# Batch 0 of attention prepared in the tail of expert layer one, the other batches' statistics taken inside attention, and a new GpSimd order behind the lists

## Chip, core and metric

The kernel runs on one core of one Trainium2 chip. The metric is the device time of one launch in microseconds. An engine is one of PE (TensorE), DVE (VectorE), ACT (ScalarE), POOL (GpSimd) and SP (SyncE, which here only issues DMAs).

## What is computed

Three layers are applied in turn to x of 8 batches x 512 rows x 128 channels: expert layer one, attention, expert layer two.

```python
x = x + 0.5 * ffn(layernorm(x))      # 8 experts, top 2, capacity 640 rows each, plus a shared expert
x = x + attn(layernorm(x))           # 16 heads of 8 channels, 4 key/value heads, causal
x = x + 0.5 * ffn(layernorm(x))
# attn: q, k, v = x @ w_qkv.T (ternary weights); rms_norm(q), rms_norm(k); rotary embedding;
#       q * gain; softmax(q k^T / sqrt(8), causal) v; rms_norm(y) @ w_proj.T (ternary weights)
```

## The kernel before

`x` stays on chip as 32 tiles of 128 rows x 128 channels. A batch is 4 tiles (`TPB`). `build` emits `ffn(0)`, `attention()`, `ffn(1)`, each as a block with one hand-written instruction stream per engine. Engines meet at the end of a block, and inside one they are tied by semaphores only.

**An expert layer** is 16 sections of 8 units (`SEG`), 128 units (`UNITS`) in all: six chunks of the shared expert, the eight routed experts e = 0 to 7, and the two last chunks. In a unit n, PE computes gate and up (`gate_up(n)`), ACT the silu, DVE the product h (`hidden(n)`), and PE three units later the down projection (`down`). PE may start `gate_up(n)` when `hidden(n-2)` is done. Each matmul of a routed expert is three, with operands split into a high and a low part. POOL makes the low parts of two of an expert's three weights (`split_low(e)`, two instructions), after ACT has made the high parts (`high_weights`). The first unit of expert e >= 2 waits for them.

POOL also gathers the rows of each expert by indirect DMA (`gather_rows(e)`, 5 DMAs), once the lists of rows are made, and scatters the weighted results (`put_rows(e)`, 5 DMAs). PE turns the gathered rows of expert e around in the section before (`turn_rows(e)`, in the sixth unit of the section). DVE weights the result of an expert (`receive`, L807), and for e >= 2 it must wait until the scatter of e - 2 has left the same buffer. POOL's order behind the lists is written out by hand.

In the last units DVE adds the routed rows, chunk by chunk (`add_routed(c)`, two adds, in unit 121 + c), adds the last shared chunk (`receive(15)`), and in layer one it measures every tile again for the next layernorm (`remeasure(c)`, four `bn_stats`), chunks 0 to 5 between the adds and chunks 6 and 7 at the end.

**Attention** starts on DVE with `join_stats`, seven small instructions that make means and variances out of the measurements, for batch 0 and then for the others; POOL makes 1/sqrt by a power (L1205, L1207), DVE normalises batch 0 (`norm_x`), PE turns it (L1446), ACT copies it, PE projects it (L1455), ACT copies q, k, v. POOL squares them (L1234), DVE sums the squares (L1376), ACT takes logarithm and exponential (`norm`, each with an automatic table load), POOL refines (L189 to L192) and scales (L1241), and DVE rotates (L1170 and on). POOL then stacks k (`stack_k`), PE turns k (L1472) and q, and the maxima of the scores begin: PE L1487, DVE L1397, one unit of two PSUM banks ahead. Keys are copied into zeroed tiles (`kt`, L1370).

Later batches go through the same steps beside the scores, masks and values of earlier ones. The place of every job in every engine's stream comes from a table of numbers (`PREPARE`, `WHEN`, and offsets for each engine in `turns`), and each engine runs its stream strictly in order. POOL normalises batches 1 to 7 (L1224). After a batch's projection DVE adds it to x and measures it (`add_out`).

**Expert layer two** begins with `join_stats` for tiles 0 to 7, POOL's power (L369), DVE's `shift(0)` (L583) and `norm(0)` (L597 on DVE, L472 on ACT).

## Time and profile before

| | |
|---|---|
| median of 3 runs | 1024.89 us (1024.83 to 1028.32) |
| time of the profiled execution | 1023.69 us |
| its span, first to last instruction | 1021.7 us |
| PE busy | 918.0 us |
| expert layer one, attention, expert layer two | from 0, 302.6 and 734.1 us of the span |

The span is 2.0 us shorter than the execution's own time, and that execution is 1.2 us below the median. Times in rows are us from the start of the span. The figure in square brackets at a row's end is how long the engine had been idle before, and what released it. PEclk is the clock granted to TensorE as a share of full speed (2.4 GHz), 0.5 being 1.2 GHz.

### The profile page before, as it was taken

To read this page: it belongs to the slowest core of one execution; us is meant where nothing else is said; L and a number is where in the kernel's file an instruction comes from. 1 tells how busy PE (TensorE), PEld (TensorE's weight loads), DVE (VectorE), ACT (ScalarE), POOL (GpSimd) and SP (SyncE) were. 2 spreads that over 40 slices of the span, in tenths; PEclk is the share of its full clock that TensorE was granted. 3 is DMA by queue.
4 is the path that set the end of the run, shared out by engine and by line. 5 is a ranking of instruction groups with operands and counts; after the bars stand their busy time and mean duration, and the time that the engine had idled before them with its cause. 6 is when DMAs were issued, how large, how long until landed. Compare 5 with 4: busy or idle time off the path is not lost. (4 is left out here: it accounts for less than half of the span.)

```text
span 1021.7 us, 16131 instructions
## 1 busy us (share of the span) xinstructions
PE 918.0 (90%) x5419; PEld 680.6 (67%) x5419; DVE 679.2 (66%) x1993; ACT 569.5 (56%) x970; POOL 482.8 (47%) x572
## 2 busy tenths in 40 slices
PE   3999999899963798989899999899599999989998
PEld 2677779899831465656565655555367777989985
DVE  5446667787694767777776777775244574678767
ACT  3553237576513277686767676665445422657752
POOL 2380047768415346464545464523336302777760
PEclk9999999999995699999999999999789999989999
DMA  8152112331240000000000000000132320223218
GB/s 250 42 174 53 35 26 52 94 91 47 75 121 0 2 1 2 2 2 2 1 2 2 1 2 2 2 3 2 30 95 89 107 68 14 52 67 98 66 42 249
DMA packets 79889, 52.76 MB, mean 52 GB/s; under 512 B 13376, under 2 KB 72512, under 8 KB 79808
## 3 DMA queue, kind: packets, MB, share of 16 engines
q1 hardware_dynamic: 73216, 39.81, 13.4%
q0 software_dynamic: 5120, 10.82, 3.8%
q10 hardware_dynamic: 1472, 1.12, 0.4%
q8 instruction: 43, 0.70, 0.3%
q14 instruction: 38, 0.31, 0.1%
HBM read 31.28 MB, written 20.19 MB: 50 GB/s over the span
## 5 line engine op out<-in xcount | busy, mean ns | idle before, releaser
L1397 DVE CUSTOM_DVE_ANT_0 a_unread<-ps,a_causal 128x128 bf16<-128x128 f32 (+3 forms) x512 | 231.3, 488 | 100.1 <-PE ps L1487 97.6
L494 ACT ACTIVATE silu<-ps 128x512 f32<-128x512 f32 (+1 forms) x256 | 132.6, 518 | 253.1 <-PE ps L950 252.5
L785 DVE TENSOR_TENSOR h<-ps,silu 128x512 f32<-128x512 f32 (+1 forms) x256 | 150.8, 589 | 168.5 <-ACT silu L494 163.4
L1339 ACT ACTIVATE a_pm<-ps 128x1024 f32<-128x1024 f32 x160 | 164.1, 1026 | 52.2 <-PE ps L1506 49.9
L1487 PE MATMUL ps<-a_kt,a_qt 128*128 128x128 f32 (+3 forms) x512 | 162.7, 377 | 10.9 <-DVE a_negm L1397 7.8
L1268 POOL TENSOR_SCALAR_AFFINE_SELECT a_pm<-a_pm 128x512 f32<-128x512 f32 (+1 forms) x160 | 89.1, 564 | 133.2 <-ACT a_pm L1339 133.2
L400 POOL DMA_INDIRECT first<-xn_rows,gidx x80 | 85.8, 1073 | 140.2 <-DVE gidx L743 117.0
L1487 PEld LDWEIGHTS ps<-a_kt,a_qt 128*128 128x128 f32 x512 | 86.7, 195 | 86.0 <-DVE a_negm L1397 62.7
L1506 PE MATMUL ps<-a_qt,a_kt 128*128 128x128 f32 (+3 forms) x512 | 112.8, 332 | 3.1 <-DMA a_qt<-a_nmt 3.1
L792 DVE TENSOR_TENSOR h_lo<-h,h_hi 128x320 fp32r<-128x320 f32 (+1 forms) x162 | 100.5, 620 | 0.0
L420 POOL DMA_INDIRECT routed_rows<-second,sidx x80 | 82.5, 1031 | 36.4 <-issue 22.3
L1520 PE MATMUL ps<-a_pm,a_v 128*32 128x512 f32 (+3 forms) x1024 | 94.8, 444 | 0.0
L501 ACT CAST h_hi<-h 128x320 fp32r<-128x320 f32 (+1 forms) x184 | 92.2, 501 | 3.7 <-DVE h L785 3.7
L1506 PEld LDWEIGHTS ps<-a_qt,a_kt 128*128 128x128 f32 x512 | 80.4, 190 | 12.0 <-DMA a_qt<-a_nmt 5.8
L950 PE MATMUL ps<-xgthi,whi 128*128 128x320 f32 x256 | 81.8, 320 | 6.3 <-POOL wlo L410 6.3
L950 PE MATMUL ps<-xt_hi,sg_hi 128*128 128x512 f32 x128 | 74.1, 579 | 7.1 <-DVE su_lo L610 3.5
L950 PE MATMUL ps<-xgtlo,whi 128*128 128x320 f32 x256 | 80.3, 314 | 0.0
L950 PE MATMUL ps<-xgthi,wlo 128*128 128x320 f32 x256 | 80.1, 313 | 0.0
L977 PE MATMUL ps<-h,sd_f 128*128 128x512 f32 x144 | 73.6, 599 | 1.2 <-DVE h L785 1.2
L950 PEld LDWEIGHTS ps<-xgthi,whi 128*128 128x128 f32 x256 | 49.4, 193 | 7.2 <-POOL wlo L410 6.8
L950 PE MATMUL ps<-xt_hi,sg_lo 128*128 128x512 f32 x128 | 51.7, 404 | 0.0
L950 PE MATMUL ps<-xt_hi,su_hi 128*128 128x512 f32 x128 | 51.7, 404 | 0.0
(237 smaller groups left out, 1798.7 us busy)
## 6 DMA issues: line engine op xcount, KB each, us to landing
routed_rows<-zero SPq DMA_DIRECT2D x16, 512.0 KB, 5.6
first<-routed_rows SPq DMA_DIRECT2D x20, 256.0 KB, 5.0
xn_rows<-xn SPq DMA_DIRECT2D x16, 256.0 KB, 2.4
wraw<-rg SPq DMA_DIRECT2D x16, 256.0 KB, 2.9
wraw<-ru SPq DMA_DIRECT2D x16, 256.0 KB, 3.2
wraw<-rd SPq DMA_DIRECT2D x16, 256.0 KB, 4.0
wraw<-routed_rows SPq DMA_DIRECT2D x12, 256.0 KB, 4.5
x<-x_in SPq DMA_DIRECT2D x4, 512.0 KB, 9.4
```

The costliest lines, as they stand in the source:

```text
L400: pool.indirect_dma_start(out=xg[:, j, :], out_offset=None, in_=xn_dram, in_offset=bass.IndirectOffsetOnAxis(gidx[:, j:j + 1], 0), bounds_ ...
L494: act.activation(s_[:, n % 2, 0:width(n)], ps[:, 2 * (n % 2), 0:width(n)], ACT.Silu).then_inc(S["silu_made"], 1)
L501: act.copy(hs[0][:, at % SPLITS, 0:width(n)], h_[:, n % SPLITS, 0:width(n)]).then_inc(S["h_hi"], 1)
L785: dve.tensor_tensor(h_[:, n % SPLITS, 0:w], ps[:, 2 * (n % 2) + 1, 0:w], s_[:, n % 2, 0:w], ALU.mult)\
L792: dve.tensor_tensor(hs[1][:, q, 0:w], h_[:, r, 0:w], hs[0][:, q, 0:w], ALU.subtract).then_inc(S["lo_by_dve"], 1)
L950: mm = pe.matmul(ps[:, 2 * (n % 2) + bank, 0:width(n)], w[a], rhs[b], start=(j == 0), stop=(j == len(parts) - 1))
L1268: pool.affine_select(out=diag, in_=diag, pattern=pattern, base=0, channel_multiplier=-1, compare_op=ALU.is_ge, fill=0.0).then_inc(A["maske ...
L1339: act.activation(pm[q % 2][:, c, :], ps[:, bank:bank + 2, :].rearrange("p b c -> p (b c)"), ACT.Exp, scale=SC).then_inc(A["exp_made"], 1)
L1397: last = dve.tensor_tensor_reduce(out=unread[:, m % 2, part], in0=ps[:, BX + m % 2, part], in1=causal[:, SEQ - keys:SEQ], scale=-1.0, scal ...
L1487: mm = pe.matmul(bank[:, n * keys:(n + 1) * keys], qt[b % 3][:, 2 * half + i, t * P:(t + 1) * P], kt[b % 3][:, g, 0:keys], start=True, sto ...
L1506: mm = pe.matmul(ps[:, bank + o // 512, o % 512:o % 512 + SEQ - k * P], kt[b % 3][:, r, k * P:(k + 1) * P], qt[b % 3][:, i, k * P:SEQ], st ...
L1520: mm = pe.matmul(ps[32 * r:32 * r + 32, BO, k * P:SEQ], v1[b % 3][:, k, r, :], pm[q % 2][:, c, o:o + SEQ - k * P], start=(i == 0), stop=(i ...
```

## The change

1. *Batch 0 early.* Statistics, normalisation, turning, projection, squares, their sum and the logarithm and exponential of batch 0 move from the start of attention into the last units of layer one, in a PSUM bank and in tiles that are reserved for them there (on the right side of the on-chip memory, over the place of the experts' rows). The block of attention starts with POOL's refinement. DVE zeroes one key tile before the rotation of batch 0 and the other two behind its `low_q`.
2. *Other statistics inside attention.* The `remeasure` of layer one is gone for all chunks but the first. DVE measures batch b + 1 and joins its statistics right behind the sum of squares of batch b, and POOL takes the power in `norm_x(b + 1)`. Batch 1 is done behind the zeroing.
3. *Start of layer two.* The join, the power and the shift of tiles 0 to 7 move into the last batches of attention.
4. *New order behind the lists* in both expert layers: `gather_rows(5)` moves behind `split_low(2)` and `put_rows(0)`, `put_rows(2)` ahead of `split_low(5)`, `gather_rows(7)` ahead of `split_low(6)`.

```diff
@@ ffn, POOL
-                        for e in range(6):
+                        for e in range(5):
                             gather_rows(e)
                         split_low(2)
                         put_rows(0)
+                        gather_rows(5)
                         split_low(3)
...
+                        if f == 0:
+                            pool.wait_ge(A["vars_made"], 1)
+                            pool.tensor_tensor(rstd[:, 0:TPB], stat[:, 6, 0:TPB], neg_half[:, 0:TPB], ALU.pow).then_inc(A["roots_made_x"], 1)
+                            pool.wait_ge(A["qkv_kept"], 2)
...
@@ ffn, ACT
+                        def batch_roots():
+                            act.wait_ge(A["ms_made"], 1)
+                            act.activation(ms[:, 0, :], ms[:, 1, :], ACT.Ln).then_inc(A["logs_made"], 1)
+                            act.wait_ge(A["logs_made"], 1)
+                            act.activation(ms[:, 2, :], ms[:, 0, :], ACT.Exp, scale=-0.5).then_inc(A["roots_made"], 1)
...
+                            if f == 0 and n == UNITS - 3:
+                                batch_turned()
+                            if f == 0 and n in (UNITS - 2, UNITS - 1):
+                                batch_projected(n - UNITS + 2)
+                            if f == 0 and n == UNITS + 2:
+                                batch_roots()
@@ ffn, DVE
+                            if f == 0 and n == UNITS:
+                                batch_squares()
                             if UNITS - 7 <= n <= UNITS:
                                 add_routed(n - UNITS + 7)
-                            if f == 0 and UNITS - 6 <= n <= UNITS - 1:
-                                remeasure(n - UNITS + 6)
-                        if f == 0:
-                            for c in range(BEFORE, CHUNKS):
-                                remeasure(c)
+                            if f == 0 and n == UNITS - 6:
+                                batch_stats()
+                            if f == 0 and n == UNITS - 5:
+                                batch_norm()
@@ ffn, PE
+                            if f == 0 and n == UNITS - 3:
+                                batch_turn()
+                            if f == 0 and n in (UNITS - 2, UNITS - 1):
+                                batch_project(n - UNITS + 2)
@@ attention, POOL
...
+                        norm(0)
                         pool.memset(qn[:, :, :, NEG_ROW:RG].bitcast(F32), 0.0)
...
                         def scores(q, c):
 
+                            if (q, c) == (SETS * BATCH - 2, 0):
+                                tiles = GROUPS_T[0]
+                                pool.wait_ge(S["vars_made"], 3)
+                                pool.tensor_tensor(rstd[:, tiles], stat[:, 6, tiles], neg_half[:, tiles], ALU.pow).then_inc(S["rstd_made"], 1)
@@ attention, DVE
+                        def stats(b):
+
+                            for t in range(TPB * b, TPB * (b + 1)):
+                                dve.bn_stats(st[:, t, :], x[:, t, :]).then_inc(S["rows_measured"], 1)
+                            dve.wait_ge(S["rows_measured"], TPB * (b + 1))
+                            join_stats(dve, mine, slice(TPB * b, TPB * (b + 1)), A["vars_made"])
...
                             dve.tensor_scalar(ms[:, 1, :], ms[:, 0, :], 1.0 / HD, EPS_RMS, ALU.mult, ALU.add).then_inc(A["ms_made"], 1)
+                            if b + 1 < BATCH:
+                                stats(b + 1)
...
+                            if b == BATCH - 2:
+                                dve.wait_ge(A["rows_measured"], BATCH - 1)
+                                join_stats(dve, mine, GROUPS_T[0], S["vars_made"])
```

**POOL behind the lists.** This is POOL's stream in layer one from its last low part of h on; the DMAs `first<-xn_rows` are `gather_rows`, `routed_rows<-second` are `put_rows`, and a pair of `wlo` is `split_low(2)`, `(3)`, `(4)` and so on. Before:

```order
L391 TENSOR_TENSOR h_lo<-h,h_hi 128x512 x3
L400 DMA first<-xn_rows,gidx 128x136 x30
L409 TENSOR_TENSOR wlo_0<-wraw,whi_0 128x512
L410 TENSOR_TENSOR wlo_0<-wraw,whi_0 128x512
L420 DMA routed_rows<-second,sidx 8192x128 x5
L409 TENSOR_TENSOR wlo_0<-wraw,whi_0 128x512
L410 TENSOR_TENSOR wlo_0<-wraw,whi_0 128x512
L420 DMA routed_rows<-second,sidx 8192x128 x5
```

And now:

```order
L413 TENSOR_TENSOR h_lo<-h,h_hi 128x512 x3
L422 DMA first<-xn_rows,gidx 128x136 x25
L431 TENSOR_TENSOR wlo_0<-wraw,whi_0 128x512
L432 TENSOR_TENSOR wlo_0<-wraw,whi_0 128x512
L442 DMA routed_rows<-second,sidx 8192x128 x5
L422 DMA first<-xn_rows,gidx 128x136 x5
L431 TENSOR_TENSOR wlo_0<-wraw,whi_0 128x512
L432 TENSOR_TENSOR wlo_0<-wraw,whi_0 128x512
L442 DMA routed_rows<-second,sidx 8192x128 x5
```

The low weights of expert 2 stand behind 25 gathers, not 30, and the last five gathers stand behind the first scatter.

**DVE inside attention.** This is DVE's stream at the sum of squares of batch 2, where `a_unread,a_negm<-ps,a_causal` is a maximum that PE waits for. Before:

```order
L1376 TENSOR_REDUCE a_ms<-a_sq 128x80
L1377 TENSOR_SCALAR a_ms<-a_ms 128x80
L1397 ISA a_unread,a_negm<-ps,a_causal 128x256
L1397 ISA a_negm 128x1
L1397 ISA a_unread,a_negm<-ps,a_causal 128x256
```

And now:

```order
L1460 TENSOR_REDUCE a_ms<-a_sq 128x80
L1461 TENSOR_SCALAR a_ms<-a_ms 128x80
L1452 BN_STATS st<-x 128x6 x4
L207 TENSOR_TENSOR stat<-st 128x4
L208 TENSOR_TENSOR stat<-st 128x4
L209 TENSOR_TENSOR stat<-st 128x4
L210 TENSOR_SCALAR stat<-stat 128x4
L211 TENSOR_TENSOR stat<-stat 128x4
L212 SCALAR_TENSOR_TENSOR stat<-stat 128x4
L213 TENSOR_SCALAR stat<-stat 128x4
L1487 ISA a_unread,a_negm<-ps,a_causal 128x256
L1487 ISA a_negm 128x1
```

Eleven instructions stand ahead of the next maximum, at six of the eight batches (1 to 6).

**ACT around the end of layer one.** The branches are the end of the block and the start of attention. Before:

```order
L494 ACTIVATE silu<-ps 128x512 x5
L511 COPY dt_0<-ps 128x512
L289 UNCONDITIONAL_BRANCH
L1281 UNCONDITIONAL_BRANCH
L1285 COPY a_xat<-ps 128x512
L1292 COPY a_qkv<-ps 128x384 x2
L1306 ACT_TABLE_LOAD
L1306 ACTIVATE a_ms<-a_ms 128x80
L1308 ACT_TABLE_LOAD
L1308 ACTIVATE a_ms<-a_ms 128x80
```

And now:

```order
L561 COPY a_qkv<-ps 128x384
L540 COPY dt_0<-ps 128x512
L566 ACT_TABLE_LOAD
L566 ACTIVATE a_ms<-a_ms 128x80
L568 ACT_TABLE_LOAD
L568 ACTIVATE a_ms<-a_ms 128x80
L311 UNCONDITIONAL_BRANCH
L1369 UNCONDITIONAL_BRANCH
```

Both table loads stand behind the copy of the last down projection and ahead of the block's end.

## Rows read from the trace of the kernel before

**Rows 1.** The page, busy time, share and instructions of each engine.
```profile
PE 918.0 (90%) x5419; PEld 680.6 (67%) x5419; DVE 679.2 (66%) x1993; ACT 569.5 (56%) x970; POOL 482.8 (47%) x572
```

**Rows 2.** Timeline around expert 2, layer two: start, us, engine, line, operation, [idle before].
```profile
894.96 0.99 POOL L400 DMA_INDIRECT first<-xn_rows,gidx  x1 [0.30 <-issue]
...
901.26 1.27 POOL L409 TENSOR_TENSOR wlo<-wraw,whi 128x512 fp32r<-128x512 f32 x1
...
901.29 2.83 DVE L792 TENSOR_TENSOR h_lo<-h,h_hi 128x320 fp32r<-128x320 f32 x1
...
903.81 0.64 PE L950 MATMUL ps<-xgthi,whi 128*128 128x320 f32 x1 [3.17 <-POOL wlo L410]
...
921.75 0.48 DVE L792 TENSOR_TENSOR h_lo<-h,h_hi 128x320 fp32r<-128x320 f32 x1
```

**Rows 3.** Timeline of PE, turning of gathered rows, once a section, both layers.
```profile
175.59 0.71 PE L1019 MATMUL ps<-cst,first 128*128 128x128 f32 x5
...
243.14 0.74 PE L1019 MATMUL ps<-cst,first 128*128 128x128 f32 x5 [1.34 <-DVE second L807]
...
897.27 0.71 PE L1019 MATMUL ps<-cst,first 128*128 128x128 f32 x5
...
927.37 0.71 PE L1019 MATMUL ps<-cst,first 128*128 128x128 f32 x5
...
939.47 0.71 PE L1019 MATMUL ps<-cst,first 128*128 128x128 f32 x5
...
965.13 0.74 PE L1019 MATMUL ps<-cst,first 128*128 128x128 f32 x5 [1.33 <-DVE second L807]
```

**Rows 4.** Windows: from:to, us, busy PE, PEld, DVE, ACT, POOL, PEclk, DMA.
```profile
182.80:186.20 3.40, 3.40 (x16) 3.40 (x15) 0.89 (x2) 1.10 (x3) 2.49 (x4) 0.51 0.80 240
350.00:360.20 10.20, 8.74 (x26) 5.04 (x25) 7.05 (x33) 2.88 (x6) 8.40 (x13) 0.51 0.01 2
903.00:909.80 6.80, 5.99 (x22) 6.00 (x23) 2.89 (x5) 2.37 (x5) 5.41 (x6) 0.51 0.51 157
```

**Rows 5.** Timeline from layer one's end to the first maximum, all engines.
```profile
297.73 0.59 ACT L511 COPY dt<-ps 128x512 f32<-128x512 f32 x1 [4.26 <-PE ps L977]
...
300.65 1.63 DVE L824 BATCH_NORM_STATS2 st<-x 128x6 f32<-128x128 f32 x8
302.61 0.17 DVE L197 TENSOR_TENSOR stat<-st 128x4 f32<-128x4 f32 x1 [0.33 <-PEq L289]
...
303.68 1.06 POOL L1205 TENSOR_TENSOR stat<-stat,neg_half 128x4 f32<-128x4 f32 x1 [29.33 <-DVE stat L203]
...
309.52 0.52 POOL L1208 MEMSET a_qn<- 128x512 f32 x1
...
312.56 1.25 POOL L1234 TENSOR_TENSOR a_sq<-a_qkv 128x640 f32<-128x640 f32 x1
...
315.22 1.28 ACT L1308 ACT_TABLE_LOAD   x1
...
316.86 0.32 POOL L189 TENSOR_TENSOR a_ms<-a_ms 128x80 f32<-128x80 f32 x1 [3.05 <-ACT a_ms L1308]
...
318.87 0.83 DVE L1170 TENSOR_TENSOR a_nrm<-a_qkv,a_rs 128x640 f32<-128x640 f32 x1 [3.96 <-POOL a_rs L1241]
...
331.54 0.69 DVE L1397 CUSTOM_DVE_ANT_0 a_unread<-ps,a_causal 128x512 bf16<-128x512 f32 x1 [7.65 <-PE ps L1487]
```

**Rows 6.** Timeline inside attention, batch 4 being prepared, DVE and PE.
```profile
486.56 0.81 DVE L1376 TENSOR_REDUCE a_ms<-a_sq 128x80 f32<-128x640 f32 x1
...
488.57 0.51 PE L1487 MATMUL ps<-a_kt,a_qt 128*128 128x256 f32 x2 [0.67 <-DVE a_negm L1397]
...
500.70 0.63 PE L1472 MATMUL ps<-cst,a_kn 128*128 128x128 f32 x4 [0.90 <-POOL a_kn L1255]
```

**Rows 7.** Timeline of DVE from the end of attention into layer two.
```profile
734.09 0.17 DVE L197 TENSOR_TENSOR stat<-st 128x8 f32<-128x8 f32 x1 [0.33 <-PEq L1185]
...
736.94 0.60 DVE L597 TENSOR_SCALAR xn<-x,stat 128x128 f32<-128x128 f32 x2
```

173 lines of the change are left out of this document (110 added, 63 removed).

## The prediction

> **What bounds the kernel now.** I read the page first: PE is busy for 918.0 of 1021.7 us and no other engine for more than 680 [rows 1]. So time is won only where PE stands or runs at the low clock, and lost wherever something new makes it stand. The timelines show where PE stands. In the expert layers it waits for the low weights of expert 2 [rows 2], and later for the result of expert 5, behind a scatter [rows 3]. At the seam between layer one and attention nothing feeds it: batch 0 goes through a chain of small steps over four engines [rows 5]. The same in small at the second seam [rows 7]. Inside attention PE waits little, but twice in each batch for other engines' preparation of the next one [rows 6]. The windows give the clock: 0.51 of full speed, the lower level with its edges, for 3.4, 6.8 and 10.2 us after stretches in which PE stood or worked thinly [rows 4].
>
> **The change, part by part. The order behind the lists.** An undisturbed section takes 939.47 - 927.37 = 12.10 us. Five sections took 243.14 - 175.59 = 67.55 us in layer one and 965.13 - 897.27 = 67.86 us in layer two [rows 3], so 7.05 and 7.36 us are lost there. Most of it is the wait of 3.17 us for `split_low(2)` [rows 2], the low clock behind it (1.7 us lost in layer one, 3.4 us at most in layer two, half of the time at 0.51 [rows 4]), and 1.3 us for expert 5's result [rows 3]. Five gathers took 901.26 - 894.96 = 6.3 us [rows 2]. Behind 25 gathers the split starts 6.3 us earlier and ends near 897.5, and PE wants it at 903.81 - 3.17 = 900.64. The wait goes, and the clock's fall with it.
>
> What is late next? I lay POOL's new stream out against PE's sections, which now start at 900.64, 912.74 and so on each 12.10 us: a split 2.6 us, five gathers or a scatter 6.5 us. `put_rows(0)` ends at 904.1, `gather_rows(5)` at 910.6, `split_low(3)` at 913.2: PE waits 0.45 us. `put_rows(1)` ends at 919.7, `split_low(4)` at 922.4, `gather_rows(6)` at 929.0, `put_rows(2)` at 935.4, `split_low(5)` at 938.2, and expert 5 is due at 937.4: PE waits 0.8 us. Then `gather_rows(7)`, `split_low(6)` at 947.6 (due 950.4) and `put_rows(3)` at 954.1, in time for DVE's result of expert 5 near 958.7, so that wait goes too. The gathers of 5, 6 and 7 have cover of over 15 us each. Gain: 7.05 - 1.25 = 5.8 us in layer one, 7.36 - 1.25 = 6.1 us in layer two.
>
> **The seam before attention.** Now the rotation of batch 0 starts at 318.87 [rows 5]. Afterwards it needs the end of layer one, plus POOL's refinement. On DVE the tail loses six packs of four `bn_stats` ahead of the last add (0.82 us a pack, half of 1.63 [rows 5]), 4.9 us, and gets one pack, a join (at most 303.68 - 302.61 = 1.07 us with the signal to POOL [rows 5]), four normalisations (no row here, taken as 1.1 us, between one and two packs) and a sum of squares (0.81 us [rows 6] and a small instruction): about 4.1 us. So the last add stays near 300.0, and the two packs of 1.63 us behind it go. PE gets four turns and four projections in units that DVE paces; I let its last down projection slip by 0.3 us. POOL is idle for 29.33 us [rows 5], so its power (1.06 us) and squares (1.25 us) are free.
>
> ACT then closes the layer: copy of the last result at 297.73 + 0.3, done at 298.6, then twice a table load with its operation, 316.86 - 315.22 = 1.64 us each [rows 5], to 301.9. This is later than DVE's last add and sets the end of the block. With 0.33 us for the passage, and 318.87 - 316.86 = 2.01 us of refinement and scaling [rows 5], the rotation starts at 304.2. Gain 318.87 - 304.2 = 14.7 us. What comes behind keeps its length if its covers hold. The zeroing of one key tile (1.8 us, estimated from its place in the old chain) lies under the refinement. POOL's fills, 312.56 - 309.52 = 3.04 us [rows 5], now lie under the rotation, and POOL's next job is due when the rotation is done, 3.4 us later. The other two key tiles (4.3 us) and the statistics of batch 1 (1.8 us) lie in DVE's 7.65 us before the first maximum [rows 5]. POOL's power and normalisation of batch 1 have several us before PE turns it.
>
> One price is unknown: the fills beside the rotation, where before POOL stood still. DVE's subtraction of 128x320 took 0.48 us alone and 2.83 us when it started with POOL's `split_low(2)` [rows 2]: a POOL instruction with two inputs holds up a DVE one with two inputs. The fills have none. I take 0, with 3.0 us as the other end, and nothing below zero. The Trainium skill, GPSIMD Engine Reference, section 1, says that POOL's way into SBUF is shared with VectorE and that DVE instructions with two SBUF inputs contend; the trace agrees for that pair, and by the rule alone the rotation would pay up to those 3.0 us and the gain here would be 11.7.
>
> **The seam before layer two.** Join, power and shift (736.94 - 734.09 = 2.85 us [rows 7]) leave the path. Where they go, POOL and DVE have only masks and small divisions with gaps between them. Gain 2.85 us.
>
> **Statistics inside attention.** In batches 1 to 6 DVE now does a pack of `bn_stats` (0.82 us) and a join (about 1.0 us) ahead of the next maximum, 1.8 us. PE waits there already, 0.67 us [rows 6]: it has used up its one unit of lead, so the 1.8 us pass through in full. But 12 us later PE waits 0.90 us for the stacked k [rows 6], which hangs on the sum of squares and on POOL, neither of which is delayed; that wait is absorbed. Net 0.9 us in batches 2 to 6. For batch 1, where I count no later wait, 1.8 us. Together 5 x 0.9 + 1.8 = 6.3 us lost.
>
> The clock is the second price here. PE will stand for 0.67 + 1.8 = 2.5 us at a time. A stand of 3.17 us brought the lower level for 6.8 us; one of 1.33 us left five turns at 0.74 us against 0.71, no fall [rows 2 to 4]. 2.5 us is between them, nearer to the first, but it may be split by the moment at which it falls. I count a fall in half of the five (batch 1 runs at the low clock anyway, 350.00 to 360.20 [rows 4]), each 1.7 to 3.4 us, taken as 2.5: 6.3 us lost. The ends are 0 and 5 x 3.4 = 17 us.
>
> POOL's power in `norm_x`, 1.1 us in each of seven batches, delays masks that are made several us before their values are due: nothing.
>
> **Sum.** 1023.69 - 5.8 - 6.1 - 14.7 - 2.85 + 6.3 + 6.3 = 1006.8 us for a profiled execution. The median of the runs was 1.2 us above it, so 1008 us.
>
> **Rivals.** *(a) The clock does not fall inside attention.* For: waits of 0.67 us leave it alone. Against: 2.5 us is near the 3.17. Time: 1008 - 6.3 = 1002, and 999 if POOL's new order leaves no wait either. *(b) It falls in every batch, for 6.8 us.* Time: 1008 + 10.7 = 1019. *(c) The clock stays low for long after each burst.* After the thin stretch at batch 1 it stayed low for 10.2 us, with PE busy for 8.74 of them [rows 4], which costs up to 5.1 us. If all six bursts do that, attention loses 6.3 + 6 x 5.1 = 36.9 us against 29.45 us gained, and the kernel is slower, 1032. It decides from (29.45 - 6.3) / 6 = 3.9 us of clock loss in a batch. Against: behind expert 2 the clock came back after 3.4 and 6.8 us under dense work. *(d) The tail does not take batch 0 for free.* If the steps wait for one another and each hand-over is exposed, layer one ends later by up to the length of these steps in the old chain, near 312.5 - 306 = 6.5 us; with the 3.0 us of the fills, 1017. Against: DVE gives up as much work there as it gets. *(e) The order behind the lists only moves the wait* from expert 2 to 3 and 5. My layout has 1.25 us of it; with two or three more a layer and the clock falling again nothing is gained there: 1008 + 11.9 = 1020.
>
> **How the numbers follow.** The forecast, 1003 to 1013, gets 0.50. (a) 0.20, (b) 0.10, (c) 0.05, (d) 0.10, (e) 0.05. The range from 999 to 1019 leaves out (c), (e) and the far ends of (b) and (a). A measurement of this kernel can tell some 0.5%, 5 us, from no change, so faster means under 1019.8. Faster: forecast, (a), most of (d) and half of (b), 0.88. Same: the rest of (b) and (e), 0.08. Slower: (c), 0.04.
>
> **What will show it.** The first wait of PE L950 for POOL's low weights should be gone, two small ones for experts 3 and 5 in its place, and five sections should take 61.8 us. The rotation of batch 0 should start 14 to 15 us earlier against the last add of layer one, with ACT's exponential as the last instruction before the block's end, and should itself take as long as before, or longer by what the fills cost. Behind the sum of squares PE should wait 2.5 us and, for the stacked k, nothing; PEclk in the windows behind it tells (a), (b) and (c) apart. Layer two should start without the 2.85 us. I am wrong if DVE's lead is larger than I read it, if the clock is lower through attention, or if the end of layer one moves.

## The result and the profile after

The changed kernel takes 1019.75 us (median of 10 runs, 1017.47 to 1022.65), the kernel before 1026.51 us beside it (10 runs, 1024.83 to 1028.32): a ratio of 0.9934, interval 0.9923 to 0.9946. It is faster by 0.66%. The forecast was 1008 us, 1.6% faster, with a range from 999 to 1019 us. The profiled execution after took 1020.56 us, its span is 1018.5 us.

Where the two profiled executions differ, stage by stage (each border is the start or end of a row of the timelines; 1021.7 - 1018.5 = 3.2 us in all, less than the medians differ, since before's profile lies 2.8 us under its median and after's 0.8 us above):

| stage | before | after | difference | forecast |
|---|---|---|---|---|
| layer one, to its last add | 300.73 | 299.96 | -0.8 | -5.8 |
| last add to first maximum of batch 0 | 30.8 | 18.9 | -11.9 | -14.7 |
| first maximum to last add of attention | 401.3 | 415.4 | +14.1 | +12.6 |
| to the copy of layer two's first turned tile | 6.34 | 3.37 | -3.0 | -2.85 |
| rest of layer two | 282.5 | 280.9 | -1.7 | -6.1 |

The page of the changed kernel, busy time, share and instructions (answers to [rows 1]):

```profile
PE 921.8 (91%) x5419; PEld 683.5 (67%) x5419; DVE 693.0 (68%) x2035; ACT 570.5 (56%) x970; POOL 484.9 (48%) x578
```

PE is busy for 3.8 us more with the same instructions, which fits more time at the low clock (the windows below). The changed kernel's lines are further down than those of before: `gate_up` is L1017, the down projection of the experts L1052, `turn_rows` L1086, `h_lo` L842, the split of low weights L431 and L432, the maxima L1487 on DVE, the scores ahead of them L1582 on PE.

Timeline of PE, the turning of gathered rows (answers to [rows 3]):

```profile
188.18 0.71 PE L1086 MATMUL ps<-cst,first 128*128 128x128 f32 x5
202.97 0.74 PE L1086 MATMUL ps<-cst,first 128*128 128x128 f32 x5
...
908.80 0.71 PE L1086 MATMUL ps<-cst,first 128*128 128x128 f32 x5
...
923.30 0.74 PE L1086 MATMUL ps<-cst,first 128*128 128x128 f32 x5
...
961.94 0.71 PE L1086 MATMUL ps<-cst,first 128*128 128x128 f32 x5
```

The long sections of 17.7 and 18.0 us (175.59 to 193.26 before) and the wait for expert 5's result are gone. In their place every second section is long: 202.97 - 188.18 = 14.8 and 923.30 - 908.80 = 14.5 us instead of 12.1. What happens in them, from the timelines of DVE, POOL and PE (answers to [rows 2]):

```profile
911.41 1.95 DVE L842 TENSOR_TENSOR h_lo<-h,h_hi 128x320 fp32r<-128x320 f32 x1
913.05 0.42 PE L1017 MATMUL ps<-xgthi,whi 128*128 128x320 f32 x1 [0.90 <-POOL wlo L432]
...
919.13 3.29 DVE L842 TENSOR_TENSOR h_lo<-h,h_hi 128x320 fp32r<-128x320 f32 x1
919.50 1.32 POOL L431 TENSOR_TENSOR wlo<-wraw,whi 128x512 fp32r<-128x512 f32 x1
...
922.47 0.41 PE L1052 MATMUL ps<-h_hi,whi 128*128 128x320 f32 x1 [0.67 <-DVE h_lo L842]
```

Wherever POOL splits the low weights of experts 2 to 6, DVE's `h_lo` of 0.48 us takes 1.95 to 3.3 us, and PE runs out of work a little later. The same happened before at expert 2 [rows 2], but under a wait of PE that was there anyway.

The seam before attention (answers to [rows 5]) and, from the view of the block's last line, how long POOL's drain there lasts (count, min/median/max ns, first and last start):

```profile
295.06 1.69 POOL L473 TENSOR_TENSOR a_sq<-a_qkv 128x640 f32<-128x640 f32 x1 [9.75 <-ACT a_qkv L561]
...
300.56 0.27 ACT L568 ACTIVATE a_ms<-a_ms 128x80 f32<-128x80 f32 x1
303.64 0.32 POOL L199 TENSOR_TENSOR a_ms<-a_ms 128x80 f32<-128x80 f32 x1 [6.89 <-POOLq L311]
...
305.80 0.76 DVE L1250 TENSOR_TENSOR a_nrm<-a_qkv,a_rs 128x640 f32<-128x640 f32 x1
```
```profile
L311 POOLq DRAIN  x2: 8353/9652/10952, 295.0 to 988.8; - x2
```

ACT's exponential is done at 300.83, as its chain was laid out, but attention's first instruction starts 2.8 us later instead of 0.33. The drain of POOL's queue at the block's end runs from 295.02 for 8.35 us, to 303.38: 6.6 us from the end of POOL's last instruction at 296.75.

Attention: the burst on DVE and the wait of PE behind it (answers to [rows 6]), and the windows behind two of the six bursts, with PEclk as the third number from the end (answers to [rows 4]):

```profile
428.78 0.81 DVE L1460 TENSOR_REDUCE a_ms<-a_sq 128x80 f32<-128x640 f32 x1
...
429.96 0.86 DVE L1452 BATCH_NORM_STATS2 st<-x 128x6 f32<-128x128 f32 x4
...
432.56 0.50 PE L1582 MATMUL ps<-a_kt,a_qt 128*128 128x256 f32 x2 [2.46 <-DVE a_negm L1487]
```
```profile
383.80:390.60 6.80, 6.74 (x53) 4.11 (x54) 5.08 (x30) 3.99 (x7) 6.16 (x10) 1.00 0.01 2
433.60:440.40 6.80, 6.80 (x36) 4.63 (x33) 3.00 (x21) 2.60 (x3) 6.47 (x10) 0.50 0.01 2
```

PE stands 2.46 us in each of batches 2 to 6. After one of the five the clock stayed up, and the batch took 48.8 us; after four it fell to 0.50, its lower level of 1.2 GHz, for 6.8 us, and the batch took 51.0 us. Before, each took 48.1. The wait for the stacked k is gone. In batch 1 PE stands for 2.94 us instead of 1.15.

The second seam (answers to [rows 7]): ACT normalises at once, where 2.85 us of join, power and shift lay.

```profile
735.49 0.88 ACT L501 ACTIVATE xn<-x,stat 128x128 f32<-128x128 f32 x2 [4.12 <-PEq L1265]
```

### The profile page after: what moved, and what is told of

Read it like the earlier page. It is cut to its first block and busy times, and to the rows that moved or that the text cites. A ratio compares the mean times of both kernels' runs of the same rounds, so it can differ in the third digit from the quotient of the medians.

```text
span 1018.5 us, 16177 instructions
## 1 busy us (share of the span) xinstructions
PE 921.8 (91%) x5419; PEld 683.5 (67%) x5419; DVE 693.0 (68%) x2035; ACT 570.5 (56%) x970; POOL 484.9 (48%) x578
## 5 line engine op out<-in xcount | busy, mean ns | idle before, releaser
L1487 DVE CUSTOM_DVE_ANT_0 a_unread<-ps,a_causal 128x128 bf16<-128x128 f32 (+3 forms) x512 | 231.7, 488 | 98.8 <-PE ps L1582 96.6
L1582 PE MATMUL ps<-a_kt,a_qt 128*128 128x128 f32 (+3 forms) x512 | 169.0, 392 | 21.5 <-DVE a_negm L1487 18.4
L1582 PEld LDWEIGHTS ps<-a_kt,a_qt 128*128 128x128 f32 x512 | 92.0, 208 | 97.3 <-DVE a_negm L1487 71.9
L422 POOL DMA_INDIRECT first<-xn_rows,gidx x80 | 88.0, 1099 | 140.2 <-DVE gidx L793 116.9
L1601 PE MATMUL ps<-a_qt,a_kt 128*128 128x128 f32 (+3 forms) x512 | 117.3, 343 | 2.4 <-DMA a_qt<-a_nmt 2.4
L842 DVE TENSOR_TENSOR h_lo<-h,h_hi 128x320 fp32r<-128x320 f32 (+1 forms) x162 | 109.7, 677 | 0.0
L1615 PE MATMUL ps<-a_pm,a_v 128*32 128x512 f32 (+3 forms) x1024 | 97.1, 454 | 0.0
L1601 PEld LDWEIGHTS ps<-a_qt,a_kt 128*128 128x128 f32 x512 | 84.6, 199 | 10.6 <-issue 4.6
L1017 PE MATMUL ps<-xgthi,whi 128*128 128x320 f32 x256 | 80.9, 316 | 3.0 <-POOL wlo L432 2.1
L1017 PE MATMUL ps<-xt_hi,sg_hi 128*128 128x512 f32 x128 | 73.6, 575 | 8.0 <-DVE su_lo L660 4.3
L1017 PE MATMUL ps<-xgthi,wlo 128*128 128x320 f32 x256 | 79.1, 309 | 0.0
L1017 PE MATMUL ps<-xgtlo,whi 128*128 128x320 f32 x256 | 79.0, 309 | 0.0
L1017 PE MATMUL ps<-xt_lo,su_hi 128*128 128x512 f32 x128 | 51.5, 403 | 0.0
L1017 PE MATMUL ps<-xt_hi,sg_lo 128*128 128x512 f32 x128 | 51.5, 402 | 0.0
L1017 PE MATMUL ps<-xt_hi,su_hi 128*128 128x512 f32 x128 | 51.5, 402 | 0.0
```

What stands on the lines that cost most here:

```text
L422: pool.indirect_dma_start(out=xg[:, j, :], out_offset=None, in_=xn_dram, in_offset=bass.IndirectOffsetOnAxis(gidx[:, j:j + 1], 0), bounds_ ...
L842: dve.tensor_tensor(hs[1][:, q, 0:w], h_[:, r, 0:w], hs[0][:, q, 0:w], ALU.subtract).then_inc(S["lo_by_dve"], 1)
L1017: mm = pe.matmul(ps[:, 2 * (n % 2) + bank, 0:width(n)], w[a], rhs[b], start=(j == 0), stop=(j == len(parts) - 1))
L1487: last = dve.tensor_tensor_reduce(out=unread[:, m % 2, part], in0=ps[:, BX + m % 2, part], in1=causal[:, SEQ - keys:SEQ], scale=-1.0, scal ...
L1582: mm = pe.matmul(bank[:, n * keys:(n + 1) * keys], qt[b % 3][:, 2 * half + i, t * P:(t + 1) * P], kt[b % 3][:, g, 0:keys], start=True, sto ...
L1601: mm = pe.matmul(ps[:, bank + o // 512, o % 512:o % 512 + SEQ - k * P], kt[b % 3][:, r, k * P:(k + 1) * P], qt[b % 3][:, i, k * P:SEQ], st ...
```

## The experiments

Ratios are to the kernel before, run on the same chip; times of kernels that ran together may be compared directly, others by their ratios. "e1 to e7" is the time from the turning of expert 1's rows to that of expert 7, layer one / layer two; before 79.65 / 79.95, after 77.85 / 78.5 us.

| kernel | us | ratio (interval) | e1 to e7 |
|---|---|---|---|
| the change | 1019.75 | 0.9934 (0.9923 to 0.9946) | 77.85 / 78.5 |
| old_list_order | 1024.75 | 0.9993 (0.9973 to 1.0013) | 80.4 / 79.9 |
| squares_on_act | 1017.82 | 0.9934 (0.9911 to 0.9957) | 77.8 / 78.5 |
| squares_on_act_pool_late | 1018.82, one execution | | 77.8 / 78.5 |
| stats_in_gap | 1009.30 | 0.9842 (0.9816 to 0.9868) | 78.4 / 78.4 |
| stats_in_two | 1022.88 | 0.9978 (0.9966 to 0.9991) | 77.8 / 78.5 |
| split_halves | 1020.07 | 0.9949 (0.9924 to 0.9974) | 77.35 / 77.9 |
| split_when_ready | 1019.78 | 0.9924 (0.9901 to 0.9947) | 77.0 / 76.4 |
| all_three | 1004.86 | 0.9797 (0.9772 to 0.9822) | 76.5 / 76.45 |
| two_cures | 1007.73 | 0.9823 (0.9798 to 0.9847) | 77.8 / 78.5 |
| two_cures_old_list | 1012.52 | 0.9866 (0.9848 to 0.9884) | 80.4 / 79.9 |
| two_cures_one_input | 996.51 | 0.9713 (0.9683 to 0.9743) | 72.4 / 72.4 |
| all_on_time | 999.00 | 0.9736 (0.9720 to 0.9752) | 74.5 / 74.0 |
| unqueued | 1002.35 | 0.9761 (0.9737 to 0.9784) | 76.8 / 75.2 |
| unqueued_both | 1004.29 | 0.9776 (0.9752 to 0.9799) | 76.8 / 75.5 |
| idle_but_later | 1014.21 | 0.9889 (0.9873 to 0.9906) | 79.4 / 79.5 |

**The order behind the lists, undone.**

```diff
-                        for e in range(5):
+                        for e in range(6):
                             gather_rows(e)
                         split_low(2)
                         put_rows(0)
-                        gather_rows(5)
                         split_low(3)
...
```

> The changed kernel with GpSimd's order behind the lists put back as it was; all else as changed. Theory (the new order gains little, because each split of low weights now holds up a DVE subtraction in a place where PE needs it): the single long wait of PE for POOL's low weights of expert 2 comes back (3.2 us a layer), the small waits for h_lo go. Turns of the rows of experts 2 to 7 take 67.6 to 67.9 us again instead of 65.8 and 65.2, so the time is 3 to 5 us above the changed kernel's (ratio to the kernel before about 0.997 instead of 0.9934). Rival (the new order gains the 11.9 us that I forecast and something else at the layers' ends eats it): 10 us or more above the changed kernel, slower than the kernel before.

The old order gives back all that the change had gained: 1024.75 us. That is 0.6% more than the changed kernel by the ratios, about 6 us, a little above the 3 to 5 us expected; the sections show 2.5 + 1.4 = 3.9 of them. PE's one long wait for expert 2's low weights is back, 4.1 us in layer one and 3.2 us in layer two. The new order is worth something, and far less than 11.9.

**The squares of batch 0, from POOL to ACT.**

```diff
-                            pool.tensor_tensor(sq4, qk, qk, ALU.mult).then_inc(A["squared"], 1)
...
+                                act.activation(sq4, qk, ACT.Square).then_inc(A["squared"], 1)
```

> The changed kernel with the squares of batch 0 in the tail of layer one done by ACT (a Square activation right behind the copy of q, k and v) instead of POOL. Theory (the block's end waits for POOL's queue to drain: 6.6 us after POOL's last instruction in a block that holds indirect transfers, 296.75 to 303.4): POOL's last instruction in the block is now its power of 285.3, the drain is over near 292, the block ends with ACT's exponential near 301, and the first POOL instruction of attention starts 2.2 to 2.6 us earlier against the last add of layer one. Time 2.2 to 2.6 us lower than the changed kernel, if no clock period moves. Rival 1 (ACT's exit behind a table load, or fetching of the new block's instructions, costs the 2.8 us): the start stays 2.8 us behind the exponential, no gain. Rival 2: ACT's square delays the copy of the last result, and the exponential itself comes later by about 0.7 us.

Timelines of ACT and POOL at the seam, and the drain:

```profile
299.94 0.27 ACT L569 ACTIVATE a_ms<-a_ms 128x80 f32<-128x80 f32 x1
300.50 0.33 POOL L199 TENSOR_TENSOR a_ms<-a_ms 128x80 f32<-128x80 f32 x1 [15.80 <-POOLq L311]
```
```profile
L311 POOLq DRAIN  x2: 7712/9333/10954, 283.6 to 985.3; - x2
```

The passage is 0.29 us behind the exponential (300.21). From there to the rotation it takes 2.45 us, in every kernel with the squares on POOL 4.97. Of the rivals, the second has a grain of truth: against the last add the exponential now ends 1.7 us later, where it was 0.9. But the last add comes earlier itself, since DVE no longer waits 1.15 us for POOL's squares: 57.0 us after the turning of expert 7's rows, in the changed kernel 58.4, before the change 57.6. The rotation starts at 302.66 instead of 305.80. So the trace shows 3.1 us; in the time it is 1.9 us against the 1019.75 of the changed kernel, with ratios that cannot tell the two apart. Measured from the last add, as the expectation has it, POOL's first instruction of attention starts 1.7 us earlier, not 2.2 to 2.6: the exponential has become later by 0.9 against that add and now ends the block.

**A POOL instruction that nobody needs, put back in that place.**

```diff
+                            pool.wait_ge(A["qkv_kept"], 2)
+                            pool.memset(zero[:, 0:4], 0.0)
```

> The kernel with the squares on ACT, and in their old place on POOL a memset of 4 columns that nothing needs (0.1 us, waiting for the copy of q, k and v, near 294.4 us). Theory (POOL's drain takes 6.6 us from POOL's last instruction, whichever that is, in a block with indirect transfers): the block ends near 294.5 + 6.6 = 301.1 us, so the first POOL instruction of attention starts about 0.7 us later than the 300.50 with the squares on ACT and nothing on POOL. Rival (the 2.8 us came from the squares themselves, a large instruction, or from a semaphore between POOL and DVE): start at 300.5.

```profile
295.60 0.11 POOL L472 MEMSET zero<- 128x4 f32 x1 [9.72 <-ACT a_qkv L560]
...
302.58 0.32 POOL L199 TENSOR_TENSOR a_ms<-a_ms 128x80 f32<-128x80 f32 x1 [6.88 <-POOLq L311]
```

0.1 us of work holds the block open: attention starts 6.87 us behind the memset's end, 1.2 us behind the exponential (301.39) instead of 0.29. Between squares and a memset it is of no matter what the last POOL instruction does, only when it ends. This kernel ran once; the row of the trace settles the point, not its time.

**The statistics, moved into an idle place of DVE.**

```diff
                             if b + 1 < BATCH:
-                                stats(b + 1)
+                                due.append(b + 1)
...
                             last.then_inc(A["m_reduced"], 1)
+                            if m % NM == 19 and due:
+                                stats(due.pop())
```

> The changed kernel with the statistics of the next batch (four bn_stats and the join, 1.8 us) not behind the mean square but six maxima later, ahead of the first maximum of 128 columns, where DVE is idle for 1.05 us in each batch. Theory (the stand of PE of 2.46 us costs 0.7 us in a batch and the clock's fall behind it another 2.2 us in four batches, and about 3 us in batch 1): PE waits 0.67 us behind the mean square again, at most 0.8 us at the new place, no low clock after batch 1's start, period of a batch 48.1 to 48.5 us; time 10 to 14 us below the changed kernel. Rival 1 (the extra comes from POOL's power ahead of the normalisation): period stays at 48.8 or more. Rival 2 (the clock falls anyway, it is the sum of waits that counts): low periods of 6.8 us remain.

Timeline of PE in the same batch, and the window of the clock:

```profile
429.81 0.50 PE L1586 MATMUL ps<-a_kt,a_qt 128*128 128x256 f32 x2 [0.67 <-DVE a_negm L1489]
...
434.08 0.47 PE L1586 MATMUL ps<-a_kt,a_qt 128*128 128x512 f32 x1 [0.86 <-DVE a_negm L1489]
```
```profile
430.00:437.00 7.00, 6.12 (x51) 3.59 (x50) 6.37 (x40) 5.03 (x8) 4.72 (x8) 1.00 0.01 2
```

One stand of 2.46 us has become two of 0.67 and 0.86. The clock stays up in all five batches, each takes 48.1 to 48.2 us as before the change, and some 10 us are won (1019.75 against 1009.30). POOL's power, which is still there, costs nothing. Both rivals fall.

**The same in two parts**, the join ten maxima after the `bn_stats`.

> As the kernel before this one, but in two parts: the four bn_stats (0.86 us) six maxima behind the mean square, the join (1.0 us) ten maxima after that. Theory: each part lies in idle time of DVE or within PE's lead, no wait of PE over 0.7 us is added, period 48.1 us as in the kernel before the change, no low clock; 0 to 3 us below the kernel with the statistics in one piece. Rival: two pieces cost two waits, period over 48.5 us.

Timelines of POOL, DVE and PE where the join now lies:

```profile
387.20 1.56 POOL L1252 TENSOR_TENSOR a_rc<-a_nrm,cst 128x640 f32<-128x640 f32 x1
...
387.56 1.22 DVE L207 TENSOR_TENSOR stat<-st 128x4 f32<-128x4 f32 x1
...
389.19 0.67 DVE L210 TENSOR_SCALAR stat<-stat 128x4 f32<-128x4 f32 x1
...
391.79 1.41 PE L1593 MATMUL ps<-a_kt,a_qt 128*128 128x512 f32 x2 [2.61 <-DVE a_negm L1494]
```

A miss, and a useful one. I had asked only when DVE is idle, not what POOL does then: it rotates the next batch, with two inputs each time. The join's seven instructions of 1.0 us take 3.5 (387.56 to 391.04), PE stands 2.61 us, the clock falls for 3.4 us in each of five batches, a batch takes 50.7 to 51.2 us. Steps with one tensor input are drawn out as well (L210 takes 0.67 us, and 0.17 in the join ahead of the first maximum), so this run does not show that only two-input steps suffer.

**Each split in two halves around a transfer.**

> The changed kernel with each of POOL's splits of low weights for experts 2 to 6 taken apart: the first half (1.3 us) stands before the last gather or scatter of the group that was ahead of it, the second half behind that transfer. Nothing else moves. Theory (DVE's h_lo subtraction is held until POOL's two subtractions in a row are both done, 2.0 to 3.3 us instead of 0.48): the longest h_lo is now 1.3 to 1.8 us, DVE catches up in its idle times of 0.3 to 0.7 us, PE's waits for h_lo of 0.43 to 0.71 us go, and the sections of 14.4 us come down to 12.1 to 13; time 4 to 9 us under the changed kernel. Rival (the long sections come from POOL's lateness or from the transfers themselves): sections stay at 14.4 us, time within 1.5 us of the changed kernel.

```profile
919.57 1.05 POOL L444 DMA_INDIRECT routed_rows<-second,sidx  x1 [0.16 <-issue]
...
920.09 2.21 DVE L846 TENSOR_TENSOR h_lo<-h,h_hi 128x320 fp32r<-128x320 f32 x1
...
920.63 1.31 POOL L432 TENSOR_TENSOR wlo<-wraw,whi 128x512 fp32r<-128x512 f32 x1
```

The time is that of the changed kernel, where 4 to 9 us less were expected, and the sections of the two layers gain only 0.5 and 0.6 us. Now two `h_lo` are held by each split, and the second for 2.2 us: from the middle of the transfer that runs ahead of the half to the half's end, while transfers alone leave `h_lo` at 0.5 us.

**Another order, with each split near the moment when ACT's high weights are made.** The groups of five transfers are cut:

```diff
-                            split_low(4)
-                            gather_rows(6)
+                            put_rows(1, (0, 3))
+                            split_low(4)
+                            put_rows(1, (3, 5))
```

> The changed kernel with another order behind the lists: each split of low weights (in one piece) stands where ACT's high weights of that expert are just made, as the splits of experts 4 to 6 did before the change; gathers and scatters are cut between their five transfers for that. Theory (the hold costs nothing in that phase: behind ACT's copy of the high weights, DVE's subtraction was held only 1.18 us and sections took 12.10 us): all sections from expert 2 on take 12.1 to 12.5 us in both layers, PE waits for no low weights; time 7 to 10 us under the changed kernel. Rival (two-input work of POOL holds DVE at any place alike): h_lo of 2 to 3.3 us stays five times a layer, sections of 13.3 to 14.5 us, time within 2 us of the changed kernel.

Timelines of POOL and DVE, the split of expert 3, then that of expert 4:

```profile
904.32 2.79 POOL L432 TENSOR_TENSOR wlo<-wraw,whi 128x512 fp32r<-128x512 f32 x2
906.28 1.18 DVE L849 TENSOR_TENSOR h_lo<-h,h_hi 128x320 fp32r<-128x320 f32 x1
...
916.72 0.98 POOL L444 DMA_INDIRECT routed_rows<-second,sidx  x1 [0.30 <-issue]
917.08 3.52 DVE L849 TENSOR_TENSOR h_lo<-h,h_hi 128x320 fp32r<-128x320 f32 x1
917.72 2.53 POOL L432 TENSOR_TENSOR wlo<-wraw,whi 128x512 fp32r<-128x512 f32 x2
```

Splits of experts 2 and 3 in layer two (the first from rest, the second 0.09 us after the high weights were made): `h_lo` 1.18 us, section 12.07. Splits of experts 4 to 6, 1.2 to 1.4 us late: 3.3 to 3.5 us, sections of 13.3 to 13.6. That gives 2.1 us in the sections of layer two and 0.8 in layer one, where 7 to 10 us were expected, and no difference in the time that these runs can tell: behind the bursts in attention the clock was low for 34 us in this profile and for 27 in the changed kernel's.

**The three together.**

> The changed kernel with the three cures together: squares of batch 0 on ACT, statistics of the next batch in DVE's idle place, each split of low weights at the moment when ACT's high weights are made. Theory (three independent costs, of about 3, 10 and 7 to 10 us): 1019.75 - 20 to 23 = 997 to 1000 us, ratio to the kernel before 0.973 to 0.976. Rival (they overlap, since the end of one stage moves the clock's low periods of the next): 1002 to 1007.

1004.86 us, 2% under the kernel before. The sum of 20 to 23 us was too high by 5 to 8, since the order of the splits brought 3 us (against `two_cures` below) instead of 7 to 10.

**A clean base, and on it the list order alone.** The next kernels stand on the squares and the statistics as cured, so that the clock does not fall in batches 2 to 6.

> The changed kernel with two of the three cures: squares of batch 0 on ACT, statistics in DVE's idle place; GpSimd's order behind the lists as in the change. It is the base of the next three kernels: without low clock in the attention batches, what the lists cost shows cleanly. Theory (the cures add up): 1009.3 for the statistics alone, less 2 to 3 us for the end of layer one, so 1006 to 1007.5 us. Rival (the end of layer one is paid back later): 1009.

> The kernel with two cures and GpSimd's order behind the lists as before the change: the undoing of that part alone, on a base in which the clock does not fall inside attention. By the sections of the profiles (turn of expert 1's rows to that of expert 7: 80.4 and 79.9 us with the old order, 77.85 and 78.5 with the new one) the new order is worth 2.5 + 1.4 = 3.9 us: this kernel takes 3.5 to 4.5 us more than the kernel with two cures. Rival (my forecast of 11.9 us): 12 us more.

1007.73 against 1012.52 us (four runs each, 1005.33 to 1009.69 and 1011.24 to 1013.51): the new order behind the lists is worth 4.8 us, of the 11.9 that I forecast, with 2 to 3 us of play.

**POOL's subtractions as copies of one input.**

```diff
-                            pool.tensor_tensor(lo[:, 0, :], raw[:, 0, :], hi[:, 0, :], ALU.subtract)
+                            pool.tensor_copy(lo[:, 0, :], raw[:, 0, :])
```

> The kernel with two cures, but POOL's two subtractions in each split of low weights (raw less high, two inputs from SBUF) are copies of the raw weights (one input), in the same places of the same order and of the same shape; the low part of these weights is so left out of what is computed and the raw weights stand in its place. Theory (a two-input instruction of POOL holds DVE's two-input h_lo): h_lo takes 0.5 us beside the copies, PE's waits for h_lo go, the sections of 14.4 and 14.8 us take 12.1 us (where PE had waited for POOL's weights of expert 3, up to 1.2 us more); 5 to 9 us under the kernel with two cures. Rival (POOL is late, or its transfers get in the way): sections stay within 0.5 us of 14.4; time within 1.5 us of the kernel with two cures.

```profile
189.75 0.62 POOL L431 CAST wlo<-wraw 128x512 fp32r<-128x512 f32 x1
...
189.70 1.02 DVE L843 TENSOR_TENSOR h_lo<-h,h_hi 128x320 fp32r<-128x320 f32 x1
```

This kernel leaves out the low parts of two of the three weights of experts 2 to 7, and so computes something else; only its times are used. All twelve sections take 12.05 to 12.08 us, with POOL's transfers in the same order, and the time falls by 11.2 us. So the subtractions on POOL, and not the transfers, make the long sections. More than one thing changed at once, though: a copy has one input, it takes half as long (0.62 against 1.3 us), and with it goes PE's wait for expert 3's low weights, 1.23 and 0.92 us in `two_cures`. `h_lo` is still held, up to 1.02 us. Which of input count and length matters is not shown.

**An order in which POOL rests before each split** of experts 2 to 6 (`put_rows(1, (0, 1))` ahead of `split_low(4)`, and so on; the last split late).

> The three cures with an order in which POOL reaches each split of experts 2 to 6 before ACT has made the high weights, and so starts it the moment they are there (six or seven transfers between two splits; the last split comes late instead). In the kernel with the first such order the splits that started 0.1 us behind ACT's copy of the high weights held h_lo 1.18 us and left sections of 12.07 us; those that started 1.2 to 1.4 us behind it held it 3.3 to 3.5 us, with sections of 13.3 to 13.5 us. Theory (the phase decides): sections of experts 2 to 5 at 12.1 us, one of up to 13.5 us at the last split, 4 to 6 us under the 1004.9 us of the three cures, about 1000 us. Rival (the sections grow with the load of POOL's transfers, not with the phase): sections of 13.3 us stay, 1003 to 1006 us.

```profile
899.11 2.77 POOL L432 TENSOR_TENSOR wlo<-wraw,whi 128x512 fp32r<-128x512 f32 x2 [1.28 <-ACT whi L555]
...
899.80 0.93 DVE L849 TENSOR_TENSOR h_lo<-h,h_hi 128x320 fp32r<-128x320 f32 x1
...
901.06 1.18 DVE L849 TENSOR_TENSOR h_lo<-h,h_hi 128x320 fp32r<-128x320 f32 x1
```

999.0 us, ratio 0.9736, the fastest version that leaves nothing out. Nearly every section takes 12.1 us; the last, 13.6 and 13.7, has the wait for expert 5's result again, and one of 12.7 in layer one holds `h_lo` for 2.64 us. "Rests" means here that the high weights come when the transfer ahead is over or as good as over: at two splits in layer one and three in layer two they came within the last 0.1 us of it.

**What decides the length of the hold**: the place in the section, or that POOL's subtractions already stand queued behind a running transfer? In two kernels POOL must come to rest first, in the same place (`unqueued`; in `unqueued_both` it also waits between the two subtractions); in a third, `idle_but_later`, the split waits for high weights that are made 5 us later. The edits of `unqueued` and of `idle_but_later`:

```diff
+                            mine.link(pool.memset(idle[:, 0:1], 0.0))
                             pool.wait_ge(S["w_high_gu"], (NE - 2) * f + e - 1)
...
+                            if e < 7:
+                                pool.wait_ge(S["w_high_d"], (NE - 2) * f + e - 1)
```

> The kernel with two cures and the order of the change, but ahead of each split POOL does a memset of one column and waits for its completion, so that the two subtractions cannot stand queued behind a transfer that is still running; their place moves by about 0.2 us. Theory A (queueing decides): DVE's h_lo is held for one subtraction at a time, 0.9 to 1.5 us instead of 2.0 to 3.3 us, sections of 14.4 us come down to 12.1 to 13 us, 4 to 8 us under the 1007.7 us of the kernel with two cures. Theory B (the place in the section decides): holds of 2 to 3.3 us and sections of 14.4 us stay, time within 1.5 us of 1007.7.

> As the kernel before this one, and POOL also waits for its first subtraction before it starts the second. Theory A (queueing decides): DVE gets in between the two as well, no h_lo over 1.4 us, and the time is equal to or up to 2 us lower than with the first wait alone. Theory B: no change against the kernel with two cures, up to 1 us more for the waits.

> The three cures with the order in which POOL is at rest before each split (999.0 us), but the splits of experts 2 to 6 wait for ACT's high down weights, made 5 us after the high gate and up weights: POOL starts from rest, 5 us later in the section. Theory A (queueing decides): holds stay at 0.9 to 1.2 us and most sections at 12.1 us, as long as PE does not wait for the low weights themselves (it wants them about 9.8 us after the high ones; here they come 7.6 us after); 999 to 1002 us. Theory B (place decides): holds of 2 us and more come back in four sections a layer, 1.3 us each, 1004 to 1010 us.

From `unqueued`, timelines of POOL, DVE and PE:

```profile
201.18 0.13 POOL L431 MEMSET idle<- 128x1 f32 x1
201.39 1.35 POOL L433 TENSOR_TENSOR wlo<-wraw,whi 128x512 fp32r<-128x512 f32 x1
...
202.44 0.65 DVE L845 TENSOR_TENSOR h_lo<-h,h_hi 128x320 fp32r<-128x320 f32 x1
202.70 1.54 POOL L434 TENSOR_TENSOR wlo<-wraw,whi 128x512 fp32r<-128x512 f32 x1
...
194.87 0.42 PE L1020 MATMUL ps<-xgthi,whi 128*128 128x320 f32 x1 [2.60 <-POOL wlo L434]
```

Queueing decides. A memset of one column and a wait for it cut the longest hold from 3.3 to 1.45 us and bring the ratio from 0.9823 to 0.9761. The waits of PE for `h_lo` of 0.4 to 0.7 us are gone. What is left is its wait for the low weights themselves: for expert 3's, behind `gather_rows(5)`, 2.6 us in layer one and 1.0 in layer two, and 1.3 us for expert 5's in layer two. A wait between the two subtractions adds nothing; the longest hold is 1.52 us with it, where no more than 1.4 was expected. In `idle_but_later`, with the splits 5 us later, four sections in each layer take 12.06 to 12.08 us too, so the place is of no matter, though two holds started from rest last 1.5 and 1.56 us. The kernel even holds the comparison in itself:

```profile
897.70 2.81 POOL L434 TENSOR_TENSOR wlo<-wraw,whi 128x512 fp32r<-128x512 f32 x2
898.39 0.97 DVE L851 TENSOR_TENSOR h_lo<-h,h_hi 128x320 fp32r<-128x320 f32 x1
...
910.01 2.80 POOL L434 TENSOR_TENSOR wlo<-wraw,whi 128x512 fp32r<-128x512 f32 x2 [1.48 <-ACT whi L557]
910.45 1.19 DVE L851 TENSOR_TENSOR h_lo<-h,h_hi 128x320 fp32r<-128x320 f32 x1
...
921.00 1.00 POOL L422 DMA_INDIRECT first<-xn_rows,gidx  x1 [0.31 <-issue]
922.01 2.55 POOL L434 TENSOR_TENSOR wlo<-wraw,whi 128x512 fp32r<-128x512 f32 x2
922.53 2.39 DVE L851 TENSOR_TENSOR h_lo<-h,h_hi 128x320 fp32r<-128x320 f32 x1
```

The split at 910.01 started from rest and held `h_lo` 1.19 us; the next came 12.0 us later, in the same place of its section, but straight from a transfer, and held it 2.39 us in a section of 14.35 us. To stand right behind a transfer is not enough, though: so did the split at 897.70, which held `h_lo` 0.97 us. The two differ in when ACT's weights were there, 0.35 us before the transfer's end at 922.00, 0.18 us before it at 897.68. The splits of the other kernels agree (subtractions in one piece, without a memset): where the high weights came after the transfer's end or in its last 0.1 us, no `h_lo` took over 1.56 us; where they came 0.3 us or more before its end, the `h_lo` that was held took 1.9 to 3.5 us. In between there are three cases, with 0.97, 0.99 and 2.16 us.

My time for `idle_but_later` was 13 us too low: POOL's resting puts off the scatters, and PE waits up to 4.0 us for expert results:

```profile
PE ps L1095 <- DVE second L866: 4.9, 2, 4.0
```

## Why the prediction was right and where it was wrong

**The order behind the lists** is the step that failed: "Gain: 7.05 - 1.25 = 5.8 us in layer one, 7.36 - 1.25 = 6.1 us in layer two". Measured 4.8 us for both together (`two_cures` against `two_cures_old_list`). The wait for expert 2 went and the clock's fall with it, as said, and PE's wait for expert 3 came, 1.2 and 0.9 us instead of 0.45; the 0.8 us for expert 5 did not come. What I left out is DVE. I laid out POOL's stream against PE's sections as if a split cost its 2.6 us on POOL alone. Yet [rows 2] show in the same group that it holds `h_lo` for 2.83 us, and I used that row only for the fills. Before the change the split of expert 2 fell into PE's long wait, that of expert 3 cost PE 0.63 us in layer one, and those of experts 4 to 6 started from rest, where the hold is 1.18 us. In the new order nearly all of them stand queued behind transfers under a PE that has work: rival (e), the wait that only moves, with another mechanism than the late split that I gave it. It came to 7 us lost of 11.9, not all of it.

**The first seam**: the tail did nearly what was laid out. I had given its times as places in the old kernel's trace, so they are compared here from the turning of expert 7's rows (243.14 before, 241.57 after). ACT's exponential ended 59.3 us behind it where I had 58.8, the last add 58.4 where I had 56.9 (DVE's wait for POOL's squares), the turns and projections cost PE little, and the rotation took 3.3 us beside the fills, as without them. "With 0.33 us for the passage" is the term that failed: 2.8 us. That row [rows 5] was measured when POOL had been idle for 29 us. I had counted POOL's squares as free because POOL was idle; the price of a late instruction there is the drain behind it, which ran unseen before. The gain was 11.9 to the first maximum instead of 14.7. The rival (d) gave hand-overs and fills as the reason for such a loss; apart from DVE's wait for the squares it was neither.

The fills were the place for the Trainium skill's rule. SBUF — State Buffer, section "Who interferes with whom", says that a DVE instruction with two SBUF inputs contends with a GpSimd instruction that reads SBUF, not with one that only writes it. The trace agrees: five rotation instructions take 3.28 us beside memsets, 3.35 us without, but `h_lo` 3.3 us beside subtractions. The last fill, a cast that reads SBUF (L1302), met the last of the rotation, and there POOL's instruction was the longer one, 0.88 us instead of 0.29. Of the time that a blocked instruction waits, the same page of the Trainium skill says, in its section "SBUF: two separate sides", that whichever of the two starts first has the shared ports for its whole instruction. The measurement goes beyond that: the hold covered two instructions of POOL in a row, and began during the transfer ahead of them, where they were queued.

**Statistics inside attention**: right in mechanism, sized nearly right. Forecast +6.3 for the stands and +6.3 for the clock, together 12.6, measured 14.1. A batch without a fall takes 48.8 - 48.1 = 0.7 us more (0.9 forecast, so the stacked k did absorb the rest). A fall costs 51.0 - 48.8 = 2.2 us (2.5 forecast), but came in four of five batches instead of half, 8.8 us instead of 6.3. By their number the falls are nearer to rival (b), by their cost nearer to the forecast; (a) and (c) are out.

**The second seam**: right, 3.0 us against 2.85.

**POOL's power in attention** for nothing: right, by `stats_in_gap`.

So of the 13.7 us that are missing (3.2 instead of 16.9 us between the two profiles) 9.4 lie in the two expert layers, 2.8 at the first seam and 1.5 in attention. In layer one 0.8 us of them are its tail, where DVE waits for POOL's squares. In this comparison of single profiles the lists bring 1.8 + 1.4 = 3.2 us from expert 1 on, in the comparison of medians 4.8.

The chances in "How the numbers follow" do not add up as written: forecast, (a), all of (d) and half of (b) give 0.85 for faster, not 0.88, and (c) alone has 0.05, not 0.04.

## What to carry to other kernels

Before work is moved into another engine's idle time, look for what that engine's instruction holds up elsewhere: a row in which a short DVE instruction lasts several times its usual length tells the price, even where it is hidden today. A cover that hides a cost (a wait of PE over a held DVE, DVE's last pack over a drain) goes away together with the wait that the change removes, so each removed wait should be searched for what else lay under it. Bursts are better put into idle places than behind a wait: two stands of 0.7 and 0.9 us cost nothing here, one of 2.5 us cost 0.7 us and mostly 2.2 us of clock as well. The place must be free on POOL too, not only on DVE: the same join beside POOL's rotation took 3.5 us instead of 1.0.

## What was not expected of the hardware

- At the end of both expert layers, whose blocks have indirect transfers on POOL's queue, POOL's drain ends 6.6 us behind POOL's last instruction, whatever that is: a scatter ending at 274.36 and a drain to 280.96 in the kernel before, squares ending at 296.75 and a drain to 303.38, a power ending at 284.7 and a drain to 291.3, a memset ending at 295.71 and a drain to 302.3. At the end of attention, whose block has no indirect transfers, the drain of the changed kernel ends 0.07 us behind POOL's last instruction, and the next block starts 0.3 us after DVE's and 2.4 us after POOL's. That the transfers are the reason was not tested.
- POOL's two subtractions, queued behind a running transfer with their weights already there, keep DVE's two-input instruction waiting until both are done, up to 3.5 us; started from rest they let it in between (mostly 0.93 and 1.18 us). Why the queued ones count from so early was not settled.
- The clock fell to its lower level after stands of PE of 2.46 us in four of five cases, for 6.8 us, and after stands of 2.6 us in five of five, for 3.4 us; after two stands of 0.67 and 0.86 us, 4 us apart, in none of five. The other kernels repeat it: the five more that keep the stand of 2.46 us have 19 falls in 25 batches, for 6.8 or 10.2 us, and the eight more that keep the two short ones have none in these batches. Which of the stands is spared differs from kernel to kernel, and why was not settled.
